# Inverse square roots as a power on GpSimd, and a sigmoid by the hyperbolic tangent

**Profiler page.** The page is one execution under the profiler, slowest core; times in us unless marked ns, Lnnn a source line. Parts: engine busy times, 40 slices in busy tenths (PEclk is TensorE's granted clock), DMA queues, the critical chain, the costliest instruction groups (busy, mean ns, idle before and its releaser), DMA issues.

```text
span 689.5 us, 15689 instructions
## 1 busy us (share of the span) xinstructions
PE 522.4 (76%) x5088; PEld 327.4 (47%) x5088; DVE 598.7 (87%) x1893; ACT 336.5 (49%) x729; POOL 385.3 (56%) x458
## 2 busy tenths in 40 slices
PE   2777756487857877786787779887975989888877
PEld 2523321254434654433455455455753656665655
DVE  7885899689999889999997898998899799989752
ACT  7469976543554534433355454454444253444242
POOL 9131790274446668444476766665675999655100
PEclk9989997876689979788699889999896755977879
DMA  3102612315432530110026374714514411110000
GB/s 77 22 1 45 170 44 62 90 48 177 155 159 77 97 65 20 45 41 14 11 40 142 103 239 138 233 38 96 144 47 152 129 45 29 33 29 27 11 1 30
DMA packets 45352, 53.94 MB, mean 78 GB/s; under 512 B 8032, under 2 KB 34984, under 8 KB 45248
## 3 DMA queue, kind: packets, MB, share of 16 engines
q1 hardware_dynamic: 36108, 46.68, 24.5%
q10 hardware_dynamic: 8320, 6.19, 3.0%
q0 software_dynamic: 848, 0.11, 0.2%
HBM read 29.74 MB, written 15.56 MB: 66 GB/s over the span
## 4 chain that ended last, share of the span: by engine, by line
DVE 39%; issue 19%; POOL 15%; PE 11%; DMA 8%; ACT 4%; SPq 3%; DVEq 0%; POOLq 0%; ACTq 0%
DVE arena L1371 7%; DMA value_scratch<-cen 6%; POOL xq L638 6%; POOL at L656 6%; DVE dif L1478 4%; DVE sm L1483 4%; DVE arena L1346 4%; DVE rs L1490 3%; DVE bst L1511 3%; DVE ys L1503 2%; PE bank L965 2%; DVE ymax L1516 2%; PE bank L1123 2%; SPq L397 2%; PE bank L1135 1%
## 5 line engine op out<-in xcount | busy, mean ns | idle before, releaser
L656 POOL TENSOR_TENSOR at<-ex,rs 120x336 f32<-120x336 f32 x172 | 130.5, 759 | 183.1 <-DVE rs L1490 181.8
L853 ACT ACTIVATE ex<-dif 120x336 f32<-120x336 f32 x172 | 83.1, 483 | 268.8 <-DVE dif L1478 263.9
L638 POOL TENSOR_TENSOR xq<-arena 128x480 f16<-128x480 f32 x172 | 178.0, 1035 | 26.5 <-ACT arena L729 20.3
L1123 PE MATMUL bank<-ident,at 120*84 120x120 f32 x688 | 124.5, 313 | 61.3 <-POOL at L656 60.1
L1135 PE MATMUL bank<-atT,val 84*32 84x120 f32 (+1 forms) x1376 | 106.4, 318 | 21.9 <-ACT atT L861 14.5
L1123 PEld LDWEIGHTS bank<-ident,at 120*84 120x84 f32 x688 | 76.7, 140 | 78.3 <-POOL at L656 75.8
L1110 PE MATMUL bank<-arena,xq 128*128 128x84 f16 x1376 | 99.2, 225 | 11.1 <-DMA arena<-arena 5.6
L1483 DVE TENSOR_REDUCE sm<-ex 120x16 f32<-120x336 f32 x172 | 85.1, 495 | 23.6 <-ACT ex L853 23.4
L1472 DVE TENSOR_REDUCE mx<-bank 120x16 f32<-120x336 f32 x172 | 85.6, 497 | 20.2 <-PE bank L1110 20.1
L1110 PEld LDWEIGHTS bank<-arena,xq 128*128 128x128 f16 x1376 | 87.8, 111 | 29.5 <-POOL xq L638 7.1
L861 ACT COPY atT<-bank 84x480 f32<-84x480 f32 x172 | 92.3, 537 | 1.5 <-PE bank L1123 1.5
(11 more groups left out here) (199 smaller groups left out, 658.7 us busy)
## 6 DMA issues: line engine op xcount, KB each, us to landing
perm_scratch<-arena SPq DMA_DIRECT2D x16, 512.0 KB, 3.3
arena<-perm_scratch SPq DMA_DIRECT2D x16, 512.0 KB, 5.3
val<-value_scratch SPq DMA_DIRECT2D x86, 84.0 KB
arena<-split_scratch SPq DMA_DIRECT2D x8, 512.0 KB, 5.4
val<-value_scratch SPq DMA_DIRECT2D x86, 42.0 KB
arena<-arena SPq DMA_DIRECT2D x48, 66.0 KB
value_scratch<-fT ACTq DMA_DIRECT2D x11, 256.0 KB, 5.2
value_scratch<-cen ACTq DMA_DIRECT2D x11, 256.0 KB, 4.6
```

The source lines that it names most:

```text
L638: ins = g.tensor_tensor(out, src, cen, ALU.subtract)
L656: g.tensor_tensor(by_head(at[0:ROWS, k, :]), by_head(ex[0:ROWS, k, :]), spread(heads(rs[0:ROWS, k, :]), SPAN), ALU.mult).then_inc(S["a_rea ...
L853: nc.scalar.activation(ex[0:ROWS, k, :], dif[0:ROWS, k, :], ACT.Exp, scale=HEAD_SCALE)\
L1123: ins = nc.tensor.transpose(bank[2 + k][0:COLS, ROWS * b:ROWS * b + ROWS], at[0:ROWS, k, COLS * b:COLS * b + COLS], ident[0:ROWS, 0:ROWS])
```

**Timings so far.**

| what | value |
|---|---|
| time, median of 3 runs | 689.97 us (685.54 to 692.06) |
| the profiled execution: its own time, its span | 691.33 us, 689.5 us |
| mean granted TensorE clock | 0.839 |
| busy: DVE, PE, POOL, ACT | 598.7, 522.4, 385.3, 336.5 us |
| ScalarE's table loads, 1283 ns each | 22: 9 ahead of square roots, 8 ahead of exponentials, 2 of sigmoids, 2 of SiLUs, 1 of a copy |
| square roots on ScalarE; reciprocals of them on VectorE | 11 of 295 ns; 11 of 163 ns |
| GpSimd's own small operations: 128x20 subtraction; 128x1 memset | 235 ns; 100 ns |

**Task.**

```python
def reference(x, ctx, ...):          # x (8, 32, 512), ctx (8, 512, 512)
    x = x + graph_attention(ctx, layernorm(x))
    x = x + attention(layernorm(x))
    x = x + ffn(layernorm(x))

def graph_attention(coords, feats):  # two layers, then a third projection
    # four sorted orders of the points (Morton and Hilbert keys), windows of 10 neighbours
    for each layer:
        scores = einsum('bihd,bjhd->bhij', qh, qh) / sqrt(32)
        h = W_conv @ (softmax(scores) @ qh @ W_lin + b_lin)
        feats_l = lrelu((h - mean(h)) / sqrt(var(h) + 1e-5)).max(neighbours)
    h3 = W_conv3 @ concat(feats, feats1, feats2)
    return lrelu((h3 - mean(h3)) / sqrt(var(h3) + 1e-5))

def attention(x):                    # Q, K, V are x times bound vectors
    return (where(causal, sigmoid(4 * scores), 0)) @ V
def ffn(x):
    return (silu(x1) * x2) @ w3.T + b3
```

**Change tried.** The ten later inverse square roots of the variances (all but the first) move from ScalarE (square root) and VectorE (reciprocal) to GpSimd, which adds the epsilon and raises the sum to the power -0.5. GpSimd takes them at step 4 of a pass, at steps 14, 18 and 36 of the last pass, and four behind the passes. The sigmoid becomes a hyperbolic tangent of half the argument; the mask now holds one half in place of one, and the masked multiply adds 1 first.

```diff
--- before.py
+++ after.py
@@ -86,7 +86,7 @@
         "c_edge": all_rows(edge3),
         "c_headmask": ((q[:, None] % C) // 8 == np.arange(HEADS)).astype(np.float32),
         "c_iota": np.tile(np.arange(N, dtype=np.float16), (128, 1)),
-        "c_causal": ((s // C == t // C) & (s <= t)).astype(np.float32),
+        "c_causal": ((s // C == t // C) & (s <= t)).astype(np.float32) / 2,
 
         "c_key_rows": pairs(np.stack([np.ones(CMP * N), -np.ones(CMP * N), np.tile(np.arange(N) % 256, CMP)])),
 
@@ -243,6 +243,8 @@
         res = take(2 * N).rearrange("p (a n) -> p a n", a=2)
 
         alpha = sb("alpha", [128, 12], F32)
+        safe = sb("safe", [128, 2], F32)
+        minus_half = sb("minus_half", [128, 2], F32)
 
         def spread(v, n):
 
@@ -319,6 +321,7 @@
         UNIT_AT = 21
         HEAD_DMAS = 4 * M
         AFTER = 16
+        ROOTED = (1, 3, 12)
 
         def features(u, l):
             return FX[:, u, :] if l == 0 else F1[:, u, :]
@@ -680,25 +683,39 @@
                 else:
                     g.tensor_tensor(wb, sgn, wb, ALU.add).then_inc(S["bound"], 1)
 
+            roots = [1]
+            link(g.memset(minus_half[:, :], -0.5))
+
+            def inverse_root(n):
+
+                roots[0] += 1
+                pool.wait_ge(S["var_ready"], roots[0])
+                link(g.tensor_scalar(safe[:, 0:n], mv[:, 0:n, 1], 1e-5, None, ALU.add))
+                g.tensor_tensor(rstd[:, 0:n], safe[:, 0:n], minus_half[:, 0:n], ALU.pow).then_inc(S["std_ready"], 1)
+
             form_x(0, 0, 0)
             for p in range(len(PASSES)):
-                spare = {}
+                spare = {ROOT_AT: [lambda p=p: inverse_root(PASSES[p - 1][1] + 1)]} if p else {}
                 if p == len(PASSES) - 1:
                     for a in range(3):
                         for i in range(5):
-                            spare[6 + 5 * a + i] = [lambda a=a, i=i: binding(a, i)]
+                            spare.setdefault(6 + 5 * a + i, []).append(lambda a=a, i=i: binding(a, i))
+                    for j in ROOTED:
+                        spare.setdefault(12 + 2 * j, []).append(lambda: inverse_root(1))
                 pipeline(pool, p, step, 1, spare)
+            inverse_root(2)
+            for j in ROOTED:
+                inverse_root(1)
+
 
 
         @block.scalar
         def _(act):
             link = chain(act, "act_link")
-            roots = [0]
 
             def root(n):
 
-                roots[0] += 1
-                act.wait_ge(S["var_ready"], roots[0])
+                act.wait_ge(S["var_ready"], 1)
                 nc.scalar.activation(rstd[:, 0:n], mv[:, 0:n, 1], ACT.Sqrt, bias=eps_col[:, 0:1])\
                     .then_inc(S["std_ready"], 1)
 
@@ -789,17 +806,15 @@
                                          bias=b12[:, m:m + 1]).then_inc(S["ffn_g"], 1)
 
             def after(u, j):
-                if j in (1, 3, 12):
-                    root(1)
-                    if u == 1 and j == 3:
-                        gates(0)
+                if u == 1 and j == 3:
+                    gates(0)
                 elif j == 7:
                     for a in range(2):
                         act.wait_ge(S["att_T"], 2 * u + a + 1)
                         nc.scalar.copy(qkT[:, 4 * a:4 * a + 4, :], four(bank[6 + a][:, :])).then_inc(S["att_Tc"], 1)
                 elif j == 9:
                     act.wait_ge(S["att_sc"], u + 1)
-                    nc.scalar.activation(sg[:, :, :], four(bank[6][:, :]), ACT.Sigmoid, scale=4.0 * 128 ** -0.5)\
+                    nc.scalar.activation(sg[:, :, :], four(bank[6][:, :]), ACT.Tanh, scale=2.0 * 128 ** -0.5)\
                         .then_inc(S["att_sg"], 1)
                 elif j == 15:
                     act.wait_ge(S["ffn_T"], u + 1)
@@ -865,10 +880,9 @@
                 behind(factors, p, t - 2, k)
 
             for p in range(len(PASSES)):
-                first = {ROOT_AT: [lambda p=p: root(PASSES[p - 1][1] + 1)]} if p else {
+                first = {} if p else {
                     12 + i: [lambda i=i: clear_keys(1, i)] for i in range(8)}
                 pipeline(act, p, step, 2, spare_work(p, first, prepare, after))
-            root(2)
             for j in range(AFTER):
                 after(1, j)
             gates(1)
@@ -1185,7 +1199,8 @@
             def inverse_root(n):
 
                 dve.wait_ge(S["std_ready"], variances[0])
-                link(v.reciprocal(rstd[:, 0:n], rstd[:, 0:n]))
+                if variances[0] == 1:
+                    link(v.reciprocal(rstd[:, 0:n], rstd[:, 0:n]))
 
 
             c1 = lambda i: cs[:, i:i + 1]
@@ -1446,7 +1461,8 @@
                         gated(0)
                 elif j == 10:
                     dve.wait_ge(S["att_sg"], u + 1)
-                    v.tensor_tensor(sgm[:, :, :], sg[:, :, :], window(causal, 0, [[0, 4], [1, 128]]), ALU.mult)\
+                    v.scalar_tensor_tensor(sgm[:, :, :], sg[:, :, :], 1.0, window(causal, 0, [[0, 4], [1, 128]]),
+                                           ALU.add, ALU.mult)\
                         .then_inc(S["att_m"], 1)
                 elif j == 12:
                     dve.wait_ge(S["att_o"], u + 1)
```

**Outcome.** The edit hardly moved the run time (+0.47%).

The changed kernel takes 692.81 us, median of 20 runs (687.94 to 695.3), against 689.6 us of 20 runs before (685.54 to 693.26). The ratio is 1.0047 with a 95% interval of 1.0026 to 1.0068, so it is slower by 3.2 us (1.8 to 4.7 us when the interval is taken of 689.6 us). The two profiled executions happen to lie close together (691.33 us before, 691.9 us after, spans 689.5 and 689.9 us); what the change costs has to be read stage by stage, not from the two spans.

A forecast was written before the change was run, and what follows sets the result against it. VectorE was taken to set the pace in the passes. Removing 3.5 us (sigmoid 1.7, one root 0.6, reciprocals 1.2) and adding 2 us (binding pairs 1, end roots 1) gave 1.5 us faster: 688.5 us, range 684 to 693.5.

The forecast's parts named there:

- the price of the roots on GpSimd: Cost of add-and-power pairs on GpSimd: 1 us for two pairs in the binding stretch, 1 us more over four end roots.
- VectorE sets the pace in the passes: In the passes VectorE is busy almost without a gap, and ScalarE's exponential waits for it in nearly every step.
- most table loads were free: A table change counts only where VectorE waits for the exponential; three of seven round trips, at pass changes, give nothing.
- the sigmoid's two loads cost 1.7 us: In the last pass, the sigmoid's two loads leave VectorE idle for 1.68 us, counted as 1.7 us removed.
- the sigmoid's load behind the passes was free already: At the end, the tanh's input comes from TensorE 0.86 us after its load is done, so no gain.
- the mask's multiply keeps its size: The masked multiply after the tanh takes as long as before, adding nothing to the sum.
- the change from one pass to the next yields and costs nothing: At pass changes ScalarE loses about 2.9 us while VectorE finishes the former pass; the next sum starts without idle time.
- six reciprocals would give 1.2 us: Six reciprocals of 0.16 us with their handoff leave VectorE, removing about 1.2 us.
- GpSimd's two pairs in the stretch where it binds the attention weights: Two add-and-power pairs while GpSimd is the later engine: 0.4 to 0.6 us each, together 1 us added.
- 0.6 us would come back at a root: In the last pass VectorE idles 0.58 us at one root; moving it removes 0.6 us; two other roots show no wait.
- the four roots behind the passes would cost 1 us together: Variance to use goes from 0.56 us to 0.6 to 0.9 us on GpSimd, over four roots 1 us more.
- The prediction's way to the other side: Power on GpSimd takes microseconds: 2.5 us a pair adds 8 us and 4 us, about 699 us; slower by over 1%: 0.09.

**Why the prediction was right about the waits and wrong about the sign.**

The main cause of the slower time is that an inverse square root on GpSimd is longer than on ScalarE and VectorE, at places where VectorE waits for it, waits for GpSimd's later work or is slowed beside that work. The graph attention runs in four passes; six of the ten moved roots lie inside them (three at the changes from one pass to the next, three in the last pass, where the rest of the network for the first half is inserted) and four behind them. With only the four roots behind the passes on GpSimd the kernel was 2.6 us slower (ratio 1.0037, 1.0008 to 1.0065); with only the six inside the passes it was 2.3 us slower (1.0034, 1.0005 to 1.0062). The tanh alone made it faster by 3.2 us (0.9953, 0.9919 to 0.9987). The whole change came out 3.2 us slower (1.0047, 1.0026 to 1.0068). The three parts add up to 1.7 us; each is known to some 2 us, so that is no contradiction. The prediction had said 688.5 us, 1.5 us faster, with a range of 684 to 693.5 us and 0.84 for a change within 1%; the time, 692.81 us, lies in the range, on the other side of the time before. That it lies there is owed to the width of the range and not to the sum.

The step that failed is the price of the roots on GpSimd. The prediction's sum put 1.8 us off (a wait of 0.6 us and six reciprocals) against 2 us on, so the ten roots cost next to nothing and the sigmoid's 1.7 us decided. Read from the traces the ten roots cost 4.6 us, gains included: 2.7 us inside the passes and 1.9 us behind them.

**That VectorE sets the pace in the passes, and that most table loads were free: right.** Eighteen of the 22 loads of 1.28 us vanished and ScalarE's busy time fell by 26 us, and the only waits of VectorE seen to go with them were 1.68 us at the sigmoid and 0.58 us at one root.

**That the sigmoid's two loads cost 1.7 us: right.** Each step has one sum of exponentials on VectorE. The sums on the sigmoid's two sides moved from 4.10 to 2.33 us apart, 1.77 us, and the time with the tanh alone fell by an amount whose interval (0.9 to 5.6 us) holds that. The Trainium skill, "ScalarE activation tables: per-element evaluation and per-set limits", in the section "What a function is on this engine", says that functions of two sets are one load of 1283 ns apart and functions of one set need none. This trace agrees: every load took 1283 ns, and the tanh between exponentials had none.

**That the sigmoid's load behind the passes was free already, and that the mask's multiply keeps its size: right.** In the changed kernel the tanh there waits 2.16 us for TensorE, where the sigmoid waited 0.86 us for it after its load. The multiply took 1.10 and 0.69 us before, and with the added 1 it took 1.09 and 0.69 us.

**That the change from one pass to the next yields and costs nothing, and that six reciprocals would give 1.2 us: wrong, and the first part of the failed step.** The reciprocals did go, and at the first change VectorE's normalisation starts 0.34 us sooner behind the variance. But from the start of the variance to the sum behind VectorE's finishing work it is longer: 7.38 to 7.61 us at the first change, 7.50 to 7.76 us at the second, 9.87 to 10.25 us at the third, where three steps later 0.49 us are lost. In all kernels with these roots on GpSimd and in all without, the figures repeat within 0.03 us. At the first change the pair of an addition and a power on GpSimd delays its next subtraction by 1.0 us and the one behind it by 0.55 us, and that one then falls on VectorE's second finishing operation: the scalar-tensor-tensor took 1.40 us in place of 0.69 us, the subtraction 1.20 us in place of 1.03 us. The Trainium skill, "SBUF — State Buffer", in the section "SBUF: two separate sides", says that VectorE with two SBUF inputs and a GpSimd operation that reads SBUF lock a pair of ports for a whole instruction, whichever starts first, and the other stands still. The trace agrees in that case: GpSimd started first and ended at 276.71, and VectorE needed 0.56 us from there. What made the subtraction itself longer is not shown.

**That GpSimd's two pairs in the stretch where it binds the attention weights would cost 1 us, and that 0.6 us would come back at a root: the place was right, the cost too small, and the gain was lost again.** The pair is 0.22 us for the addition and 0.57 us for the power with 0.08 us between, 0.87 us where 0.4 to 0.6 us was assumed. The wait of 0.58 us at the first of these roots did go. But from the end of VectorE's wait for the third projection's matmuls to the second variance of the last pass's inserted work it is 19.23 us in the changed kernel and 18.69 us before, 0.54 us longer with that gain counted; from there to the seventh sum it is 19.67 us and 18.70 us, 0.97 us longer. Most of the loss is waiting: the subtraction that GpSimd takes late feeds TensorE's scores, and VectorE's maximum waited 2.08 us for them in three steps where it had waited 0.54 us. Besides, one residual addition went from 0.79 to 1.48 us beside GpSimd's work. At the last root in the passes, from its variance to the third sum, it is 6.33 us and was 6.10 us, 0.23 us longer.

**That the four roots behind the passes would cost 1 us together: mis-sized.** From variance to use it is 1.23, 0.99, 0.98 and 1.00 us, where it was 0.63, 0.56, 0.56 and 0.57 us: 1.88 us. The nearest row, a 128x20 subtraction of 0.24 us, was right for the addition and far too low for the power. Three more powers ahead of each of these roots made the kernel 8.5 us slower (about 4 to 13 us), with 8.0 us more of VectorE waiting for them in the trace, so this price is paid in full.

**The sum again, from rows:** pass changes 0.23 + 0.26 + 0.49, last pass 0.54 + 0.97 + 0.23, together 2.72 us; behind the passes 1.88 us; the tanh 1.77 us off. That is 2.83 us slower, inside the measured 1.8 to 4.7 us. How the loss inside the passes is shared between the changes and the last pass rests on these rows; the times do not split it. The prediction's way to the other side, a pair of 2.5 us on GpSimd and a kernel of 699 us, had the right mechanism with a pair nearly three times too slow.

What stays open: that VectorE's operations in the passes are stretched by GpSimd's work beside them, and by the port that the skill names, is read from rows that coincide; no run took that work away. Neither was it tried to take these roots at other steps of a pass. The granted clock also moves single stretches by 1.6 to 2.5 us from one execution to the next, so the traces were compared step by step.

**What to carry to other kernels.**

Work removed from an engine that the pacing engine did not wait for brought nothing here, so read each single wait before a table load is counted as a gain: one pair of loads of the many was worth 1.77 us. A small operation moved onto another engine had three prices: its own time there (0.87 us for a pair), the two handoffs, and what the other engine's later work was then late for or collided with (VectorE waited 1.5 us more for scores); a column of 128 values was not free because it is small. Where several parts are changed at once, time each part by itself: here the tanh was a gain and the ten roots were a loss that outweighed it.

**What the runs showed of the hardware.**

- A GpSimd power of a 128x1 column took 0.57 us in the changed kernel (0.72 us for 128x2), an addition of the same column 0.22 us (0.25 us at the first change of a pass). The prediction had not expected the power of so few elements to be the larger part.
- Between a VectorE result and GpSimd's start lay 0.09 us, between two dependent GpSimd operations 0.08 us, and from GpSimd to VectorE 0.03 us.
- Two kernels with the same program up to the third projection, but for one memset, had a granted clock of 1.00 (2.4 GHz) over it in one execution and 0.68 in the other (0.50, which is 1.2 GHz, until 550 us and then 1.00), and VectorE waited 2.87 or 5.33 us for it.
- In the stretch where GpSimd binds the weights, 0.87 us more on GpSimd per root became 1.5 us more of VectorE's waiting for scores over two roots, equal within 0.02 us in the four kernels that moved them.
